# Queries times key weights, one head at a time, with high and low queries in one matmul

### Which function is being tuned?

```python
def _L0_xattn_ref(x, ctx, w_q, w_k, w_v, w_o, alpha):      # one head of 256
    q, k, v = x @ w_q.T, ctx @ w_k.T, ctx @ w_v.T
    return x + alpha * (softmax(q @ k.T / sqrt(256)) @ v) @ w_o.T

def _cross_attention(q_in, kv_in, wq, bq, wk, bk, wv, bv, wo, bo, bias_k, bias_v):
    qh = (q_in @ wq + bq).reshape(b, q_len, H, K)          # H = 16, K = 128, D = 256
    kh = (kv_in @ wk + bk).reshape(b, t, H, K)             # t = 512
    vh = (kv_in @ wv + bv).reshape(b, t, H, K)
    kh, vh = concat([kh, bias_k], 1), concat([vh, bias_v], 1)
    weights = softmax(einsum('bqhk,bthk->bhqt', qh, kh) / sqrt(K))
    return einsum('bhqt,bthk->bqhk', weights, vh).reshape(b, q_len, H * K) @ wo + bo

x = _L0_xattn_ref(x, ctx, ...)
x = x + _cross_attention(layer_norm(x), ctx, ...)          # twice, 16 heads each
x = x + _cross_attention(layer_norm(x), ctx, ...)
x = x + gelu(layer_norm(x) @ w_fc1 + b_fc1) @ w_fc2 + b_fc2
```

### What was edited?

`q_times_k` now does one head in a call. For each of two output chunks, the high key weights pass over the high and the low queries in one matmul of 256 columns (two halves of the bank), and the low key weights pass over the high queries in one matmul of 128 columns into the first half. ScalarE rounds the high part of the first half alone. VectorE subtracts it from the second half into `g_rest`, and adds `g_rest` to the first half for the low part. Head 0 is issued ahead of the context mix, as both heads were; head 1 behind it, ahead of the spread transposes, once `g_lo` says that head 0 has been read. Head 1's parts are taken at the head of the next step on ScalarE, and behind `cmix_lo` on VectorE. Pair 0 is computed as before.

```diff
+def g_heads_through(n, h=1):
+    return 2 * gs_through(n) - 2 + (h if n else 1)
...
+        g_rest = c_raw[:, 3 * 2 * QN:4 * 2 * QN].rearrange("p (c q) -> p c q", c=DC)
...
-            def g_parts_hi(n):
+            def g_parts_hi(n, h):
                 if n:
-                    act.wait_ge(s_done, heads_before(n))
-                act.wait_ge(g_done, gs_through(n))
-                heads = slice(0, 2 if n else 1)
-                nc.scalar.activation(gS[:, HI, :, heads], g_ps[:, :, heads], ACT.Copy).then_inc(g_hi, 1)
+                    act.wait_ge(s_done, heads_before(n) - 1 + h)
+                act.wait_ge(g_done, g_heads_through(n, h))
+                nc.scalar.activation(gS[:, HI, :, h], g_ps[:, :, 0], ACT.Copy).then_inc(g_hi, 1)
...
+                    if 1 <= a and a + 1 < PAIRS and not has_keys(n + 1):
+                        g_parts_hi(n + 1, 1)
                     if 1 <= a and n - 1 < LAST:
                         value_biases(n - 1)
...
-            def g_parts_lo(n):
-                dve.wait_ge(g_hi, gs_through(n))
-                heads = slice(0, 2 if n else 1)
-                nc.vector.tensor_tensor(gS[:, LO, :, heads], g_ps[:, :, heads], gS[:, HI, :, heads].bitcast(F32), ALU.subtract).then_inc(g_lo, 1)
+            def g_parts_lo(n, h):
+                dve.wait_ge(g_hi, g_heads_through(n, h))
+                if n:
+                    nc.vector.tensor_tensor(g_rest, g_ps[:, :, 1], gS[:, HI, :, h].bitcast(F32), ALU.subtract).then_inc(g_rest_ready, 1)
+                    dve.wait_ge(g_rest_ready, g_heads_through(n, h) - 1)
+                    nc.vector.tensor_tensor(gS[:, LO, :, h], g_ps[:, :, 0], g_rest, ALU.add).then_inc(g_lo, 1)
...
                     if 1 <= a and n - 1 < LAST:
                         cmix_lo(n - 1)
+                    if 1 <= a and a + 1 < PAIRS and not has_keys(n + 1):
+                        g_parts_lo(n + 1, 1)
...
                     if 1 <= a:
                         mix_lo(n - 1)
                     if a + 2 < PAIRS and not has_keys(n + 2):
-                        g_parts_lo(n + 2)
+                        g_parts_lo(n + 2, 0)
...
-            def q_times_k(n):
+            def q_times_k(n, h=0):
                 if n:
-                    pe.wait_ge(g_lo, gs_through(n - 1))
-                    if layer_of(n)[1] == KEY_PAIRS[layer_of(n)[0]]:
+                    pe.wait_ge(g_lo, g_heads_through(n, h) - 1)
+                    if h == 0 and layer_of(n)[1] == KEY_PAIRS[layer_of(n)[0]]:
                         wait_bank_keys(layer_of(n)[0], G)
                     pe.wait_ge(q_lo, n + 1)
-                    for h in range(2):
-                        for j in range(DC):
-                            ins = product(g_ps[:, j, h], [(lambda s: w_part(n, s, WK)[:, h, j * P:(j + 1) * P], lambda s: qS[:, n % 2, s, h])])
+                    for j in range(DC):
+                        key_part = [w_part(n, s, WK)[:, h, j * P:(j + 1) * P] for s in (HI, LO)]
+                        nc.tensor.matmul(g_ps[:, j], key_part[HI], qS[:, n % 2, 0:2, h], start=True, stop=False)
+                        ins = nc.tensor.matmul(g_ps[:, j, 0], key_part[LO], qS[:, n % 2, HI, h], start=False, stop=True)
...
-                        pe.wait_ge(g_hi, gs_through(n))
+                        pe.wait_ge(g_hi, g_heads_through(n, h))
                         ins = product(scores_ps[:, h], [(lambda s, j=j: gS[:, s, j, h], lambda s, j=j: cT[:, s, j]) for j in range(DC)],
-                                      late=0, lo_ready=lambda: pe.wait_ge(g_lo, gs_through(n)))
+                                      late=0, lo_ready=lambda: pe.wait_ge(g_lo, g_heads_through(n, h)))
...
                         mix_context(n, (lambda: query_transposes(n + 2)) if a == 0 else None)
+                        if a + 2 < PAIRS and not has_keys(n + 2):
+                            q_times_k(n + 2, 1)
                         spread_transposes(n)
```

More of the change, by code:

```diff
@@ L238, in build_program @@
             sem(s) for s in ("in_hi", "cT_hi", "c_in_hi", "vo0_hi", "vo_hi", "cvo_hi", "q_hi", "g_hi", "k_hi", "exp_done", "eb_done", "t_hi", "c_hi", "v_add_done", "x_hi", "gelu_done", "gelu_hi"))
-        chain, in_lo, cT_lo, vo_lo, cvo_lo, q_rows_ready, q_lo, g_lo, k_lo, lb_ready, shift_ready, probs_ready, rz_ready, t_lo, c_lo, first_term_ready, mix_ready, x_lo, x_added, stage_bias_used = (
-            sem(s) for s in ("dve_chain", "in_lo", "cT_lo", "vo_lo", "cvo_lo", "q_rows_ready", "q_lo", "g_lo", "k_lo", "lb_ready", "shift_ready", "probs_ready", "rz_ready",
+        chain, in_lo, cT_lo, vo_lo, cvo_lo, q_rows_ready, q_lo, g_rest_ready, g_lo, k_lo, lb_ready, shift_ready, probs_ready, rz_ready, t_lo, c_lo, first_term_ready, mix_ready, x_lo, x_added, stage_bias_used = (
+            sem(s) for s in ("dve_chain", "in_lo", "cT_lo", "vo_lo", "cvo_lo", "q_rows_ready", "q_lo", "g_rest_ready", "g_lo", "k_lo", "lb_ready", "shift_ready", "probs_ready", "rz_ready",
                              "t_lo", "c_lo", "first_term_ready", "mix_ready", "x_lo", "x_added", "stage_bias_used"))
@@ L546, in _ @@
                 nc.scalar.activation(cT[:, HI, c], cT_raw[:, c * T:(c + 1) * T], ACT.Copy).then_inc(cT_hi, 1)
-            g_parts_hi(0)
+            g_parts_hi(0, 0)
             act.wait_ge(d_raw[1][0], 16)
@@ L623, in _ @@
                         if not has_keys(n + 2):
-                            g_parts_hi(n + 2)
+                            g_parts_hi(n + 2, 0)
                         bias_exps(n + 1)
@@ L697, in queries_lo @@
                 nc.vector.tensor_tensor(qS[:, n % 2, LO], qT_ps, qS[:, n % 2, HI].bitcast(F32), ALU.subtract).then_inc(q_lo, 1)
-            def g_parts_lo(n):
-                dve.wait_ge(g_hi, gs_through(n))
-                heads = slice(0, 2 if n else 1)
-                nc.vector.tensor_tensor(gS[:, LO, :, heads], g_ps[:, :, heads], gS[:, HI, :, heads].bitcast(F32), ALU.subtract).then_inc(g_lo, 1)
+            def g_parts_lo(n, h):
[4 more added lines that the diff above has]
+                    nc.vector.tensor_tensor(gS[:, LO, :, h], g_ps[:, :, 0], g_rest, ALU.add).then_inc(g_lo, 1)
+                else:
+                    nc.vector.tensor_tensor(gS[:, LO, :, h], g_ps[:, :, 0], gS[:, HI, :, h].bitcast(F32), ALU.subtract).then_inc(g_lo, 1)
             def keys_lo(l, k):
@@ L822, in _ @@
                 nc.vector.tensor_tensor(cT[:, LO, c], cT_raw[:, c * T:(c + 1) * T], cT[:, HI, c].bitcast(F32), ALU.subtract).then_inc(cT_lo, 1)
-            g_parts_lo(0)
+            g_parts_lo(0, 0)
             for i, which in enumerate((WV, WO)):
@@ L998, in keys @@
                 elif bank == G:
-                    pe.wait_ge(g_lo, gs_through(last))
+                    pe.wait_ge(g_lo, g_heads_through(last))
                 elif bank == C and l:
@@ L1024, in q_times_k @@
                     for j in range(DC):
-                        ins = product(g_ps[:, j, 0], [(lambda s, h=h: w_part(0, s, WK)[:, h, j * P:(j + 1) * P], lambda s, h=h: qS[:, 0, s, h])
-                                                      for h in range(2)], late=1, lo_ready=lambda: pe.wait_ge(q_lo, 1))
+                        ins = product(g_ps[:, j, 0], [(lambda s, a=a: w_part(0, s, WK)[:, a, j * P:(j + 1) * P], lambda s, a=a: qS[:, 0, s, a])
+                                                      for a in range(2)], late=1, lo_ready=lambda: pe.wait_ge(q_lo, 1))
                 ins.then_inc(g_done, 1)
```

### Where does the old version spend its time?

How to read it: one execution, slowest core, us unless ns; L and a number is a source line. 1 busy time by engine, 2 the same in 40 slices (tenths; PEclk the granted TensorE clock), 3 DMA queues, 4 the chain that set the end, 5 groups by cost and what they waited for, 6 DMA issues and landing times.

```text
span 215.5 us, 5488 instructions; the slowest of 8 cores (214.5 to 215.5 us)
## 1 busy us (share of the span) xinstructions
PE 207.4 (96%) x1405; PEld 186.8 (87%) x1405; DVE 159.3 (74%) x378; ACT 144.5 (67%) x305; POOL 135.0 (63%) x207
## 2 busy tenths in 40 slices
PE   6989999899999999999999899999999999989995
PEld 5968877699899999999898688999999989978884
DVE  1555567989999878778935868999999968874452
ACT  3577685578788766686836637669888768665350
POOL 1046669959998675739850686158988966629200
PEclk9999999999999999999999999999999999999999
DMA  5986992476676454534300047744662061200000
GB/s 95 291 266 186 289 325 72 134 187 201 160 209 157 148 157 121 151 109 126 117 2 3 2 37 237 238 126 115 156 149 99 3 158 38 100 0 3 0 3 24
DMA packets 11757, 26.91 MB, mean 125 GB/s; under 512 B 1456, under 2 KB 6336, under 8 KB 11728
## 3 DMA queue, kind: packets, MB, share of 16 engines
q1 hardware_dynamic: 11728, 26.57, 43.4%
HBM read 26.42 MB, written 0.15 MB: 123 GB/s over the span
## 4 chain that ended last, share of the span: by engine, by line
PE 88%; DMA 4%; issue 2%; DVE 2%; ACT 2%; SPq 1%; DVEq 0%; ACTq 0%
PE cmix_ps L1089 22%; PE scores_ps L957 18%; PE g_ps L957 8%; PE q_bank L957 7%; PE pT_ps L1062 7%; PE x_ps L1100 7%; PE pT_ps L957 5%; DMA raw_vo<-weights 4%; PE cmix_ps L957 4%; PE q_bank L983 2%; PE pT_ps L1070 2%; PE x_ps L957 2%; PE q_bank L1176 2%; PE pT_ps L1298 1%; PE pT_ps L1157 1%
## 5 line engine op out<-in xcount | busy, mean ns | idle before, releaser
L365 POOL TENSOR_TENSOR w_kq_parts<-raw_kq,w_kq_parts 128x256 fp32r<-128x256 f32 x72 | 51.1, 740 | 20.8 <-ACT w_kq_parts L459 18.9
L365 POOL TENSOR_TENSOR w_vo_parts<-raw_vo,w_vo_parts 128x256 fp32r<-128x256 f32 x72 | 51.1, 744 | 9.4 <-ACT w_vo_parts L459 9.4
L1089 PE MATMUL cmix_ps<-probsT,c_parts 128*128 128x256 f32 x384 | 49.8, 285 | 0.4 <-ACT probsT L502 0.4
L1089 PEld LDWEIGHTS cmix_ps<-probsT,c_parts 128*128 128x128 f32 x384 | 47.5, 191 | 0.9 <-issue 0.6
L487 ACT ACTIVATE cT_raw<-scores_ps,softmax_stats 128x512 f32<-128x512 f32 x33 | 22.7, 691 | 9.4 <-DVE softmax_stats L721 8.4
L712 DVE TENSOR_REDUCE softmax_stats<-scores_ps 128x1 f32<-128x512 f32 x33 | 22.4, 680 | 2.4 <-PE scores_ps L957 2.3
L502 ACT ACTIVATE probsT<-pT_ps 128x512 fp32r<-128x512 f32 (+1 forms) x34 | 18.0, 583 | 8.2 <-PE pT_ps L1062 7.8
L745 DVE TENSOR_TENSOR probsT<-pT_ps,probsT 128x512 fp32r<-128x512 f32 (+1 forms) x34 | 21.3, 666 | 2.7 <-ACT probsT L502 2.0
L737 DVE TENSOR_SCALAR cT_raw<-cT_raw,softmax_stats 128x512 f32<-128x512 f32 x32 | 19.4, 641 | 1.7
L459 ACT ACTIVATE w_kq_parts<-raw_kq 128x1024 fp32r<-128x1024 f32 x18 | 19.1, 1062 | 2.1 <-DMA raw_kq<-weights 1.2
L379 POOL TENSOR_TENSOR bias_products<-q_rows,pair_rows_sb 128x256 f32<-128x256 f32 x16 | 12.6, 789 | 10.2 <-DVE q_rows L688 10.2
(11 more groups left out here) (170 smaller groups left out, 407.0 us busy)
## 6 DMA issues: line engine op xcount, KB each, us to landing
raw_vo<-weights SPq DMA_DIRECT2D x19, 512.0 KB, 4.3
raw_kq<-weights SPq DMA_DIRECT2D x18, 512.0 KB, 5.8
pair_rows_sb<-query_rows SPq DMA_DIRECT2D x16, 128.0 KB, 4.2
pair_rows_sb<-key_shift_rows SPq DMA_DIRECT2D x16, 128.0 KB, 5.3
raw_kq<-first_weights SPq DMA_DIRECT2D x2, 256.0 KB, 4.5
cT_raw<-cT SPq DMA_DIRECT2D x1, 512.0 KB, 6.4
c_raw<-c_rows SPq DMA_DIRECT2D x1, 512.0 KB, 5.5
pair_rows_sb<-up_bias_row SPq DMA_DIRECT2D x1, 512.0 KB, 5.5
```

The source lines that it names most:

```text
L365: ins = nc.gpsimd.tensor_tensor(wS[half][:, s, LO, at], raw[half][:, n % RAW_SLOTS, at], wS[half][:, s, HI, at].bitcast(F32), ALU.subtract)
L1089: ins = nc.tensor.matmul(cmix_ps[:, j], cS[:, s, c, j * P:(j + 1) * P], probsT[:, part, c], start=(c == 0 and (part, s) == (HI, LO)), stop ...
```

### How long did it take before?

| | |
|---|---|
| median of 3 runs | 218.28 us |
| the profiled execution | 217.02 us |
| its span, slowest core | 215.5 us (all cores 214.5 to 215.5) |
| TensorE matmuls busy | 207.4 us, 96% |
| VectorE busy | 159.3 us, 74% |
| ScalarE busy | 144.5 us, 67% |
| GpSimd busy | 135.0 us, 63% |
| 16 DMA engines | 43% |
| granted TensorE clock | full on all cores |

### Did it help?

The edit cost 6.9% of the run time.

In the comparison that followed the prediction the changed kernel took 233.1 us (median of 4 executions, 232.6 to 233.3) and the kernel before 218.7 us. The ratio is 1.069, with a 95% interval from 1.065 to 1.074: slower. The page of its profiled execution (233.34 us, span 231.8 us) has these lines. PEclk is the TensorE clock that was granted, in tenths of full speed, in 40 slices of the span.

The account below looks back on a forecast made before the run. The prediction took TensorE to bound the kernel, without idle time around the change. Five transpose delays, net of the matmul saving, added 3.7 us to 218.3 us, giving 222.0 us; it stated 221.9 us, range 218.3 to 223.6 us.

Parts of the forecast that it names:

- The steps: Five steps with later spread transposes: delays of 1.06, 0.56, 0.33, 0.54 and 1.18 us, summing to 3.7 us.
- The saving of matmuls: Key-weight matmuls on TensorE: four instead of six per head, a pair falling from 1.45 to about 1.16 us, 1.5 us saved.
- the price: Cost of alternating wide and narrow matmuls on TensorE: 1.16 us for eight, 0.145 us each.
- The wait for VectorE: Head 1 on TensorE waits for VectorE's two passes behind the mix's low part; transposes later, 3.7 us net in all.
- The other outcome: VectorE and ScalarE reach the mix's low part earlier relative to TensorE: no wait, 216.8 us; no separate chance given.
- VectorE's additional passes would be absorbed: About two more instructions per head on ScalarE and VectorE, absorbed as VectorE waits later in the step: no added time.
- TensorE's work goes on at the same speed: Rest of TensorE's work: left as in the profile before, with no term for a clock change.
- five delays: Later starts of the spread transposes in five steps, net of the matmul saving, 3.7 us together.

### Why was the prediction wrong?

The prediction was 221.9 us, with a range from 218.3 to 223.6 us and 0.30 for slower by over 2%. The first comparison gave 233.1 us. (The steps added up to 222.0 us.)

**The main cause, in two parts.** About 4.3 us come from the change: head 1's key-weight matmuls wait behind the context mix until VectorE has read head 0, five waits of 4.6 us in all. In three later comparisons, on three chips, the same two kernels gave little else: 222.9 against 217.6, 222.3 against 218.2 and 222.6 against 218.2 us, ratios of 1.018 to 1.021, with all three times inside the range. The other 11 us of the first comparison are a fall of TensorE's granted clock to 0.81 of the 2.4 GHz level, 99 to 101 us from the start of the span, that held to the end. In one and the same execution cores at full clock had spans of 219.0 to 220.3 us and the others 230.8 to 231.0 us. The two add up: 215.0 + 4.5 + 11.2 = 230.7 us of span.

**The saving of matmuls, put at 1.5 us, was put too small.** From the first key-weight matmul to the mix, twelve narrow ones took 1.28 us. Now four take 0.41 us ahead of the mix and four 0.48 us behind it. That is 0.4 us a pair, 2.0 us in all. The eight matmuls that the price was taken from (`x_ps<-cmS`) run as wide, narrow, narrow, wide and fill 1.00 us from start to start; strictly alternating ones fill 0.89. The size didn't matter for the forecast, which was counted from VectorE. The saving is real, and the wait takes back what of it lies ahead of the mix: with the wide matmuls split into narrow ones again the kernel took 223.0 us, with waits of 3.6 instead of 4.6 us.

**The wait for VectorE: right.** The prediction let head 1's matmuls wait for VectorE's two passes behind the low part of the mix, so that the spread transposes would start 1.06, 0.56, 0.33, 0.54 and 1.18 us later, 3.7 us together. Against the start of each step they started 1.02, 0.52, 0.30, 0.54 and 1.03 us later, 3.4 us, at full clock. The low part of the mix, from which it was all counted, stayed where it was in four of the five steps, 3.21 us behind the first key-weight matmul in one of them (3.23 before). In the fifth it came 0.12 us earlier, hence 1.03 instead of 1.18 us. The other outcome that the prediction named, no wait and 216.8 us, didn't come. Moving head 1 behind the attention output, with every matmul and pass kept, cut the waits to 1.4 us and the loss to 1.1 to 1.6 us.

**That VectorE's additional passes would be absorbed: not quite.** Behind the transposes 0.15 to 0.30 us more were lost in each step, 1.1 us together. About 0.1 us of it in a step is in the scores, which come a little early for head 1's low part (2.84 us instead of 2.74 from their start to what follows); for the rest, just behind the transposes, the reason is not shown. With 0.2 us gained back elsewhere, 3.4 + 1.1 - 0.2 = 4.3 us. A wait put into the kernel before, with nothing else changed, shows the same: 6.0 us of idle time moved the end of a core at full clock by 8.0 us.

**The step that failed: that TensorE's work goes on at the same speed.** The sum had five delays as its only term and left all else at the clock of the profile before, and the range ended at 223.6 us, which no fall of the clock fits into. Yet the three times of the kernel before already had one of 234.7 us, 16 us above the others, and the prediction gave nothing for it. The fall added 11.2 us. The mix of 24 matmuls, 3.08 us at full clock, took 3.44 us at 0.81.

**What the fall is.** The Trainium skill's page "TensorE: Matmul & The Clock Gate" (Part 1, on the clock gate, under "Seeing it yourself") tells of a peak-current limit that takes a die to 13/16 of the clock when three of its cores run dense matmuls, some 5 to 20 us after the third begins, holds while the load lasts and depends on the data. The level agrees with the trace: 13/16 is 0.8125, and the rows have 0.81. By that rule the fall comes early, stays, and comes with either kernel. Here the first matmul starts at 1.9 us of the span and the lasting fall of the first comparison came at 99 to 101 us. On two chips of later comparisons the clock mostly fell at 24 to 27 us and rose again 4 to 15 us later, with TensorE no less busy; on one pair of cores it fell at 8 us, for 19 us. On a third, hardly anything of it showed in the changed kernel. It also hit cores 2, 3, 6 and 7 and spared 0, 1, 4 and 5 in one execution, where the page speaks of whole dies (cores 0 to 3 and 4 to 7); in two others, of the kernel before (229.9 us) and of the kernel before with an added wait (244.5 us), it was cores 4 to 7. The measurement decides: it goes by pairs of cores or by dies, and differs between these chips. That it is the limit of which the page tells is not shown.

**Whether the change brings it on** is not settled. For it speaks that in the first comparison 4 of 4 executions of the changed kernel had it and, judged by its time of 234.7 us alone, 1 of 4 of the kernel before, and that in a later one the kernel before with waits added had it in 1 of 5 and without them in 0 of 13. Against it: none of 16 executions of the changed kernel in three later comparisons had it, the kernel before had it in 1 of 17 on one of them (229.9 us, cores 4 to 7 at about 0.89), and the short falls early in the kernel began ahead of the first new wait. The wide matmuls don't bring it on alone either: the kernel with head 1 moved has them, and 34 executions kept the clock. But beside them the changed kernel kept it too, so nothing tells the waits, the wide matmuls, the chip and chance apart for the first comparison.

### What carries over to other kernels?

When a change halves the buffers between two engines, look for what the reader does ahead of the read: here the low part of the mix on VectorE, with 2.03 us from its start to the transposes, set the time, whatever the matmuls took. Count a wait of a busy TensorE at more than its idle time: with five waits of 6.0 us added the end moved by 8.0 us, 0.4 us more for each, and in the changed kernel the 4.3 us lost and 2.0 us saved make 6.3 us for 4.6 us of waits, 0.3 us more for each. Before a range is given, look at the spread of the times before: one execution of three at 7% more means that the clock can fall, and a single comparison can then show about three times the cost of a change (14.4 us instead of 4 to 5); cores at full clock, side by side with the others in one execution, give the cost itself.

### What was not expected of the hardware?

- TensorE's granted clock has a level of 0.81 (of 2.4 GHz) that comes and goes, by pairs of cores or by whole dies: from 99 to 101 us to the end in one comparison, mostly for 4 to 15 us from 24 to 27 us on in two others, with TensorE busy for 94 to 96% of the span in all cases. Over 130 us it cost 11.2 us.
- Behind the last of five added waits of up to 1.6 us, two cores of eight ran 3.4 us at half the clock and lost 1.6 us by it: 39.4 us from the start of that step to the last matmul, against 37.8 us on the others. That the waits bring it on is not shown.
- Where matmuls of 256 and 128 columns alternate, each wide one starts 0.06 to 0.07 us behind the narrow one, and each narrow one 0.11 to 0.19 us behind the wide one. Four, two of each, fill 0.41 us, and twelve narrow ones 1.28 us.
